# Two-layer transformer block with expert layers: layer 0's expert results stored in sorted order and gathered back per batch, layer 1's norm and routing placed inside its attention

**Profile.** How to read it: one execution, slowest core, us unless ns; L and a number is a source line. 1 busy time by engine, 2 the same in 40 slices (tenths; PEclk the granted TensorE clock), 3 DMA queues, 4 the chain that set the end, 5 groups by cost and what they waited for, 6 DMA issues and landing times.

```text
span 770.8 us, 20792 instructions
## 1 busy us (share of the span) xinstructions
PE 542.4 (70%) x7160; PEld 431.7 (56%) x7161; DVE 401.6 (52%) x1082; ACT 291.6 (38%) x746; POOL 254.2 (33%) x303
## 2 busy tenths in 40 slices
PE   2939538876118358687878787788769999998950
PEld 2827437765008235555555555556548888887840
DVE  6498727773195867383738385876611111111117
ACT  1307604444002134242424243543235555555524
POOL 5065634665650023232333331000003433443430
PEclk9559759998555588697969799979889999999985
DMA  9997123333132000000000000000034444444539
GB/s 231 220 223 116 41 82 114 115 115 114 40 88 104 0 16 30 23 23 22 24 23 23 22 24 16 3 2 3 2 96 161 163 155 155 160 161 155 169 105 282
DMA packets 80938, 69.83 MB, mean 91 GB/s; under 512 B 8452, under 2 KB 66499, under 8 KB 80862
## 3 DMA queue, kind: packets, MB, share of 16 engines
q1 hardware_dynamic: 71696, 55.00, 26.2%
q0 software_dynamic: 6624, 12.70, 5.2%
q10 hardware_dynamic: 2542, 1.08, 0.6%
HBM read 22.66 MB, written 23.22 MB: 60 GB/s over the span
## 4 chain that ended last, share of the span: by engine, by line
PE 30%; issue 23%; SPq 20%; DVE 13%; DMA 6%; ACT 4%; POOL 3%; POOLq 0%; DVEq 0%; ACTq 0%
SPq L1102 5%; PE psum L1374 4%; SPq L1115 4%; SPq L245 4%; SPq L1125 4%; DMA ydram<-arena,g_id 3%; POOL ydram L824 3%; PE psum L1357 2%; PE psum L1339 2%; PE psum L1389 2%; PE psum L1397 2%; PE psum L1429 2%; DMA arena<-ydram 2%; PE psum L1419 2%; PE psum L1144 2%
## 5 line engine op out<-in xcount | busy, mean ns | idle before, releaser
L683 POOL DMA_INDIRECT sorted<-xr_all,slot x96 | 95.8, 998 | 201.2 <-DVE arena L1622 162.7
L1214 POOL DMA_INDIRECT ydram<-arena,f_id x71 | 69.7, 982 | 209.4 <-DVE f_id L1190 190.7
L1175 ACT ACTIVATE arena<-psum,b1T 128x128 f32<-128x128 f32 x284 | 81.2, 368 | 78.3 <-PE psum L1144 72.1
L1198 DVE TENSOR_TENSOR arena<-psum,b_bc 128x128 f32<-128x128 f32 x71 | 20.7, 292 | 145.9 <-PE psum L1155 96.0
L1144 PE MATMUL psum<-arena 128*128 128x128 f32 x568 | 82.6, 290 | 14.5 <-DMA arena<-arena 9.6
L1144 PEld LDWEIGHTS psum<-arena 128*128 128x128 f32 x568 | 71.1, 197 | 27.3 <-issue 19.1
L1155 PE MATMUL psum<-w,arena 128*128 x568 | 81.5, 287 | 0.4 <-issue 0.2
L1155 PEld LDWEIGHTS psum<-w,arena 128*128 128x128 f32 x568 | 69.5, 193 | 4.7 <-issue 1.1
L824 POOL DMA_INDIRECT ydram<-arena,g_id x40 | 43.2, 1080 | 36.4 <-DVE g_id L803 16.5
L1539 ACT ACTIVATE arena<-arena 128x512 f32<-128x512 f32 x32 | 20.2, 631 | 62.2 <-DVE arena L1622 61.7
L1374 PE MATMUL psum<-arena,mix 32*32 32x256 f32 x1024 | 36.8, 427 | 4.6 <-issue 4.0
(11 more groups left out here) (282 smaller groups left out, 1158.0 us busy)
## 6 DMA issues: line engine op xcount, KB each, us to landing
arena<-arena SPq DMA_DIRECT2D x71, 256.0 KB
arena<-ydram SPq DMA_DIRECT2D x24, 256.0 KB, 4.1
arena<-mix SPq DMA_DIRECT2D x40, 128.0 KB
sorted<-pre_row SPq DMA_DIRECT2D x1, 4680.0 KB
arena<-sorted SPq DMA_DIRECT2D x71, 65.0 KB
sorted<-pre_row SPq DMA_DIRECT2D x1, 2600.0 KB, 22.9
arena<-sorted SPq DMA_DIRECT2D x10, 260.0 KB, 3.1
x_all<-in_L_attn_x_dram SPq DMA_DIRECT2D x8, 256.0 KB, 6.9
```

The source lines that it names most:

```text
L683: g.indirect_dma_start(out=dst, out_offset=bass.IndirectOffsetOnAxis(ap=slot[:, choice, t:t + 1], axis=0), in_=xr_all[:, t, :], in_offset= ...
L1175: ins = act.activation(f_hT[rr % 4][:, j * P:(j + 1) * P], psum[:, 2 + rr % 2, j * P:(j + 1) * P], ACT.Relu, bias=b1T[:, bass.ds(e * FC + ...
L1214: g.indirect_dma_start(out=ydram, out_offset=bass.IndirectOffsetOnAxis(ap=f_id[rr][:, :], axis=0), in_=f_y[rr], in_offset=None, bounds_che ...
```

**Starting point.**

- median of 3 runs: 776.9 us (771.33 to 777.01)
- profiled execution, its own time: 772.59 us
- span in the trace: 770.8 us
- PE busy: 542.4 us (70%)
- VectorE (DVE) busy: 401.6 us (52%)
- ScalarE (ACT) busy: 291.6 us (38%)
- GpSimd (POOL) busy: 254.2 us (33%)
- DMA moved: 69.83 MB, mean 91 GB/s
- mean granted TensorE clock: 0.824 of full speed

**Reference program.**

```python
xn = _layernorm(x)
# layer 0: linear attention over the whole batch (16 heads of 8) and one expert of 8 per row
x = x + _L0_attn_ref(xn, ...) + _L0_ffn_ref(xn, router_w, router_b, expert_w, expert_b)
xn = _layernorm(x)
# layer 1: window attention (window 32) + attention to 64 pooled latents, gated; 2 experts of 8 per row
x = x + _L1_attn_ref(xn, ...) + _L1_ffn_ref(xn, gate_w, w1, b1, w2, b2)

def _L0_ffn_ref(x, router_w, router_b, expert_w, expert_b):
    probs = softmax(x @ router_w.T + router_b)
    top1, weights = argmax(probs), max(probs)
    y = (x @ expert_w[top1].T + expert_b[top1])      # 128 -> 128
    return y * weights
```

**Modification.**

- Layer 0's experts: a stage of `states` now takes up to two groups (tables `TURNS` and `WORKS`: groups 0 to 9 in stages 2 to 7). PE reads the expert number itself and takes weights from `weT` and the bias row from `eb_row` in place, the bias as a one-row matmul in front of the product; ScalarE moves the results out of PSUM; SyncE stores them as they stand, in sorted order, with a plain DMA. `sorted0` holds rows without the row number column.
- GpSimd gathers each batch's rows back from `ydram` by the `slot` that the routing computed (`gather_pool`, 4 indirect DMAs a batch).
- The attention's own sum into `x_all` goes from PSUM by VectorE in one step, where ScalarE copied and GpSimd added. Its bias is an f32 one-row matmul, where it was three bf16 parts.
- Second norm: batches 0 and 1 in front of the attention of layer 1; the pairs 2/3 and 4/5 inside its batch 0, 6/7 inside its batch 1. ScalarE scales the rows, where VectorE did. Routing of layer 1: inside batches 1 and 2. The scatters to `sorted1` start at a later point of the attention. One phase boundary fewer.
- The routing matmuls of layer 0 come behind the first feature matmuls. `w2`, `b2` and the prefill of `sorted1` are loaded once the gathers have landed; the attention's constants are set for one buffer at a time.

```diff
-        def group_load(sp, g):
-            ...
-            for j in range(4):
-                e = sp.value_load(expert[0:1, 0, 4 * g + j:4 * g + j + 1], min_val=0, max_val=E - 1)
-                sp.dma_start(g_w[g % 2][:, j, :, :].rearrange("p a c -> p (a c)"),
-                             mix0_e[:, bass.ds(e, 1), :, :].rearrange("p o a c -> p (o a c)")).then_inc(
-                    g_wl[g % 2], 16)
+        def groups_sp(sp):
+            def load(k):
+                if k < NGR:
+                    if k >= 3:
+                        sp.wait_ge(g_xTp, k - 2)
+                    sp.dma_start(g_x[k % 3], s0_v[:, 4 * k:4 * k + 4, :]).then_inc(g_ld[k % 3], 16)
+            sp.wait_ge(s_sc, 16 * NT)
+            for k in range(3):
+                load(k)
+            for k in range(NGR):
+                sp.wait_ge(g_yr, k + 1)
+                sp.dma_start(y0_v[:, 4 * k:4 * k + 4, :], g_y[k % 2]).then_inc(g_st[k % 2], 16)
+                load(k + 3)
-        def group_pool(g, grp):
-            ...
-            for j in range(4):
-                g.indirect_dma_start(out=ydram, out_offset=bass.IndirectOffsetOnAxis(
-                    ap=g_id[r][:, j:j + 1], axis=0), in_=g_y[:, j, :], in_offset=None,
-                    bounds_check=ydram.shape[0] - 1, oob_is_err=False).then_inc(g_sc[r], 16)
+        def group_pe(pe, k):
+            ...
+            for j in range(4):
+                e = pe.value_load(expert[0:1, 0, 4 * k + j:4 * k + j + 1], min_val=0, max_val=E - 1)
+                o = psum[:, 3, j * C:(j + 1) * C]
+                pe.matmul(o, ones_row, eb_row[:, bass.ds(e * C, C)], start=True, stop=False)
+                mm = pe.matmul(o, g_xT[k % 2][:, j * P:(j + 1) * P],
+                               weT[:, bass.ds(e, 1), :].rearrange("p a c -> p (a c)"), start=False, stop=True)
+            mm.then_inc(g_yp, 1)
+        def group_act(act, k):
+            act.wait_ge(g_yp, k + 1)
+            if k >= 2:
+                act.wait_ge(g_st[k % 2], 16 * (k // 2))
+            act.activation(g_y[k % 2].rearrange("p j c -> p (j c)"), psum[:, 3, :], ACT.Copy).then_inc(g_yr, 1)
+        TURNS = [(), (), (0,), (1, 2), (3, 4), (5, 6), (7, 8), (9,), (), ()]
+        WORKS = [(), (), (), (0, 1), (2, 3), (4, 5), (6, 7), (8, 9), (), ()]
+        def gather_pool(g, p):
+            for b in (2 * p, 2 * p + 1):
+                if p >= 2:
+                    g.wait_ge(s_yu, 2 * (p - 1))
+                for t in range(T):
+                    g.indirect_dma_start(out=yl[b % 4][:, t, :], out_offset=None, in_=ydram[0:NT0 * P, :],
+                                         in_offset=bass.IndirectOffsetOnAxis(ap=slot[:, 0, b * T + t:b * T + t + 1],
+                                                                             axis=0),
+                                         bounds_check=NT0 * P - 1, oob_is_err=False).then_inc(s_yl[b % 4], 16)
...
         def attn1_dve(v, ch):
...
             for b in range(B):
...
+                if b == 0:
+                    norm1_statistics(v, ch, 1)
+                if b == 1:
+                    norm1_statistics(v, ch, 3)
+                if b == 2:
+                    route_gates(v, ch, 1)
                 window_softmax(2 * b + 1)
+                if b == 2:
+                    emptied(v, "rt", 0)
+                    route_counts(v, ch, lg[:, :, :], rbef[:, :, :])
+                if b == 0:
+                    norm1_inverses(v, ch, 1)
...
@@ def _(v):
-            group_results(v, (B + 1, 0))
-            phase_end(v, 1)
-            v.wait_ge(s_sc, 16 * NT)
-            v.wait_ge(b_xu, 1 + B)
-            norm_dve(v, 1)
-            phase_end(v, 2)
-            routing_dve(v, 1)
-            v.wait_ge(c_init, 1)
-            attn1_dve(v)
-            phase_end(v, 3)
+            phase_done(v)
+            ch = Chain(v, s_chain)
+            norm1_statistics(v, ch, 0)
+            norm1_inverses(v, ch, 0)
+            v.wait_ge(s_phase, 3)
+            attn1_dve(v, ch)
+            phase_end(v, 2)
```

More of the change, by code:

```diff
@@ L459, in two_deep @@
             stage(eng, (B - 1, 0), None)
-        start_views(8200)
-        yl = [view(T * C).rearrange("p (t c) -> p t c", t=T) for _ in range(2)]
-        s_yl = [sem(f"s_yl{r}") for r in range(2)]
+        s_yl = [sem(f"s_yl{r}") for r in range(4)]
         s_yu = sem("s_yu")
@@ L470, in flat, with variances, inverses, norm0_dve @@
             return a[:, n:n + 1, :].rearrange("p a c -> p (a c)")
-        def norm_dve(v, layer):
-            def statistics(i):
[L475 to L488, removed]
+        def variances(v, ch, i):
+            me, qe, mo, qo = (st_all[:, i * 2 * T:(i + 1) * 2 * T, k] for k in (1, 2, 4, 5))
+            m, rs, q = (a[:, i * 2 * T:(i + 1) * 2 * T] for a in (mean, rstd, nq))
+            ch.after(v.tensor_tensor(m, me, mo, ALU.add))
+            ch.after(v.tensor_tensor(rs, me, mo, ALU.subtract))
+            ch.link(v.tensor_tensor(q, qe, qo, ALU.add))
+            ch.link(v.tensor_tensor(rs, rs, rs, ALU.mult))
+            ch.link(v.scalar_tensor_tensor(out=rs, in0=rs, scalar=C / 4.0, in1=q, op0=ALU.mult, op1=ALU.add))
+            v.tensor_scalar(rs, rs, 1.0 / C, EPS, ALU.mult, ALU.add).then_inc(s_stat, 1)
+        def inverses(v, ch, i):
+            m, rs = (a[:, i * 2 * T:(i + 1) * 2 * T] for a in (mean, rstd))
+            ch.link(v.reciprocal(rs, rs))
+            ch.link(v.scalar_tensor_tensor(out=m, in0=m, scalar=-0.5, in1=rs, op0=ALU.mult, op1=ALU.mult))
+        def norm0_dve(v):
+            ch = Chain(v, s_chain)
+            def statistics(i):
+                for n in range(i * 2 * T, (i + 1) * 2 * T):
+                    if n % T == 0:
                         v.wait_ge(s_x[n // T], 16)
@@ L491, in statistics @@
                 ch.sync()
[L493 to L501, removed]
-            def rows(i):
[L504 to L510, removed]
+                variances(v, ch, i)
+            def rows(i):
+                v.wait_ge(s_root, i + 1)
+                inverses(v, ch, i)
                 for b in (2 * i, 2 * i + 1):
@@ L522, in norm_dve, with norm0_pe @@
                 rows(i - 1)
-                if i == 2 and not layer:
+                if i == 2:
                     setup_dve(v)
             rows(NP2 - 1)
[L526 to L536, removed]
+            ch.restart()
+            setup_dve_bias(v)
+            v.wait_ge(s_lg, B)
+            src = psum[:, 7, 0:NT * E].rearrange("p (t e) -> p t e", t=NT)
+            v.tensor_tensor(lg[:, :, :], src, rb_bc[:, :].unsqueeze(1).to_broadcast([P, NT, E]),
+                            ALU.add).then_inc(s_lgu, 1)
+        def norm0_pe(pe):
             def stage(pe, prev, cur):
@@ L539, in stage @@
                     b = batch(cur)
[L540 to L543, removed]
+                    pe.wait_ge(s_xn, b + 1)
+                    if b >= 2:
+                        pe.wait_ge(s_xT, b - 1)
                     for t in range(T):
@@ L548, in stage @@
                     b = batch(prev)
-                    pe.wait_ge(s_xT, b + (B * layer + 1))
+                    pe.wait_ge(s_xT, b + 1)
                     for t in range(T):
-                        mm = pe.matmul(psum[:, 2, b * (T * E) + t * E:b * (T * E) + (t + 1) * E],
-                                       xnT(b, t * P, (t + 1) * P), rwT[:, layer, :], start=True, stop=True)
+                        mm = pe.matmul(psum[:, 7, b * (T * E) + t * E:b * (T * E) + (t + 1) * E],
+                                       xnT(b, t * P, (t + 1) * P), rwT[:, 0, :], start=True, stop=True)
@@ new lines, in norm1_statistics @@
+        def norm1_statistics(v, ch, i):
+            for b in (2 * i, 2 * i + 1):
+                v.wait_ge(s_yl[b % 4], 64 * (i // 2 + 1))
+                for t in range(T):
+                    n = b * T + t
+                    ch.after(v.scalar_tensor_tensor(out=flat(x_all, n), in0=yl[b % 4][:, t, :],
+                                                    scalar=gate[:, 0, n:n + 1], in1=flat(x_all, n),
+                                                    op0=ALU.mult, op1=ALU.add))
+            ch.sync()
+            v.sem_inc(s_yu, 2)
+            for n in range(i * 2 * T, (i + 1) * 2 * T):
+                ch.after(v.bn_stats(flat(st_all, n), flat(x_all, n)))
+            ch.sync()
+            variances(v, ch, i)
@@ new lines, in norm1_inverses, with norm1_rows @@
+        def norm1_inverses(v, ch, i):
+            v.wait_ge(s_root, NP2 + i + 1)
+            inverses(v, ch, i)
+            v.engine_nop().then_inc(s_rn, 1)
+        def norm1_rows(act, i):
+            act.wait_ge(s_rn, i + 1)
+            for b in (2 * i, 2 * i + 1):
+                for t in range(T):
+                    n = b * T + t
+                    ins = act.activation(xr_all[:, n, 0:C], flat(x_all, n), ACT.Identity, bias=mean[:, n:n + 1],
+                                         scale=rstd[:, n:n + 1])
+                ins.then_inc(s_xn, 1)
```

(151 more changed lines are left out.)

429 lines of the change are left out of this document (223 added, 206 removed).

**Outcome.** Slower: a run takes 15.5% more time than it did.

The kernel after took 897.3 us (median of 10 runs, 889.91 to 899.59), the kernel before 776.4 us (10 runs): 1.155 times the time, interval 1.151 to 1.159. The prediction was 740 us, faster. It is slower by 121 us.

The account below looks back on a forecast made before the run. It took the states part's write-back loop and the serial 57.7 us before the attention's first projection to bound the kernel where the change acts: 776.9 - 17 - 42 + 22 = 740 us, range 718 to 759 us.

Parts of the forecast that it names:

- 17 us gained in the states part: States part: without the write-back loop it ends near 190 us, about 17 us gained, a few from stages not awaiting scatters.
- 42 us gained in front of the attention: Before layer 1's attention: the serial stretch shrinks from 57.7 us to about 16 us, 42 us gained.
- The write-back of each group leaves the chain: States part: groups no longer wait for the previous group's write-back (bias adds 9.7 us apart); PE becomes the bound.
- The states part ends near 190 us, a two-group stage takes 13 to 15 us: States part: estimated from PE busy 41.14 us per 60, with five stages carrying two groups each.
- the added bias matmuls double a group's product of 1.13 us: States part, PE: a bias matmul doubles a group's product of 1.13 us.
- 16 us stay in front of the attention in place of 57.7: Before layer 1's attention: one quarter of the norm, with its gathers and constants, stays serial, about 16 us.
- The gathers did hide behind the last stages: End of the states part: the gathers were forecast to mostly hide behind the last two stages.
- 22 us come back in the attention: Layer 1's attention, first three batches of about 36 us each: inserted norm and routing work loses 22 us.
- the 58 us of PE and VectorE work: Attention's first three batches: some 40 us of VectorE work and 18 us of PE work go in.
- VectorE's idle 40 us: Attention's first three batches: VectorE has some 40 us idle, in pieces between dependent steps.
- My sentence on the other side: Attention queues stall, inserted work costs some 60 us; two-group stages at 18 us gain nothing: about 795 us; slower 0.03.

Follow-up runs that it names:

- dense biases: Kernel after, with the f32 bias matmuls of the states part given 128 rows in place of one: 842.3 us, 1.084 times the kernel before.

**Why the prediction was wrong.**

The main cause of the 121 us is that the biases in layer 0's `states` part (the stages that end its attention and work its experts) became f32 matmuls with a single row: the expert bias four times per group of four tiles, the attention's output bias once per batch. With the same matmuls given 128 rows (the bias on all partitions, times 1/128), nothing else changed, the kernel took 842.3 us in place of 897.3 us: 55 us. The single row cost in two ways, longer matmuls at the same clock and a lower clock. The second cause is the norm and routing placed inside the attention of layer 1: moved in front of it again, with everything else as in the changed kernel, the time was 868.0 us, 29 us less.

The forecast was 17 us gained in the states part, 42 us gained in front of the attention and 22 us lost inside it. Measured, by the spans of the two traces: 65 us lost, 46 us gained, 88 us lost, and 12 us lost in the start, which the forecast did not have. Point by point:

- *The write-back of each group leaves the chain* was right. PE bounds the part now, as forecast: busy 146 of 174.9 us.
- *The states part ends near 190 us, a two-group stage takes 13 to 15 us* was wrong, and this is the step that failed. I let the added bias matmuls double a group's product of 1.13 us and scaled the stage from PE's busy time in the kernel before; neither the rows of a matmul nor the clock stood in that sum. Measured, the biases and products of a group took 3.6 us where it came first in a stage and 5.8 us where it came second, such a stage 25.0 us, and the part ended at 284.7 us, 64.9 us longer than before. With 128 rows in the same matmuls a stage took 17.7 us and the part 125.6 us at a granted clock of 0.86, with one row 174.9 us at 0.61. So 49 of the 64.9 us come from the single row. By my estimate from the rows of both traces some 20 of them are longer matmuls at the same clock (a tile's bias and product took 1.44 us in place of 0.86 at the lower level, 0.83 in place of 0.44 at full clock), and the other 29 the clock, which was at its lower level for longer. The remaining 16 us are the two-group stages themselves: even without any bias matmul the part took 118.0 us, against 110.0 us in the kernel before.
- The Trainium skill, page "TensorE: Matmul & The Clock Gate", Part 1, says that a monitor sets the clock "based on how busy the PE has been recently". By that sentence alone a part in which PE's records fill 83% of the time, where they had filled 62%, should not have had the lower clock; here it had 0.61 where it had had 0.83. A lower clock itself lengthens the records, so these shares alone prove little; the run with 128 rows, with the same number of records and the same columns, busy 74% of the time at 0.86, shows that the rows made the difference.
- *16 us stay in front of the attention in place of 57.7* was right: 11.8 us. The gathers did hide behind the last stages.
- *22 us come back in the attention* was mis-sized, by 66 us: the attention went from 298.7 to 386.7 us. With norm and routing in front of it, it takes 310.5 us, so 76 of the 88 us are the inserted pieces, more than the 58 us of PE and VectorE work that I had counted in. I had set VectorE's idle 40 us against that work. The idle time was not usable: the pieces form a chain from VectorE to ScalarE to PE (sums 2.1, statistics 1.7, scaled rows 3.2, turned rows 1.0, logits 3.6 us in batch 0), and the attention's next step stands behind each of them in its engine's list. The clock is lower as well: 0.66 up to the first sum, 0.87 with the norm in front. My sentence on the other side named this stall, at 60 us, but all slower outcomes together had a chance of 3%. The other 12 us are not separated; the kernel before, with only its scatters of layer 1 started as late as in the changed kernel, took 10 us more in the attention in a single run.
- Not in the prediction at all: the start, 12.2 us longer. With the routing matmuls behind the first feature matmuls PE stood still for 11 us while VectorE worked on the routing; with them in front again, and the loads of layer 1 at the start again, the first product of the states part came 4.5 us earlier. Most of the rest goes with a stop of ScalarE of 8 us at 71 us, in every variant of the changed kernel and with the DMA engines busy only 15% beside it; its cause was not found.
- Nor was what the loads of layer 1 (a prefill of 4.7 MB, 2 MB of weights) do when moved beside the attention: PE twice waited 5 us, in the middle of a series of like matmuls, for nothing that the profile shows. With the start as before the attention's first stretch was 10 us shorter. That these loads hold up PE's instruction stream is likely but only argued; and with the norm in front of the attention the attention took 310.5 us with the loads beside it and 309.9 us without them (the latter with 128-row biases and on the other chip).

With the biases at 128 rows, norm and routing in front, and the start as before, while sorted storing, gathers and in-place weights are kept, the kernel is 2.7% slower than before (1.021 to 1.032). So also the kept part of the idea gains nothing here: it trades a loop with indirect DMAs, 8.1 to 9.7 us per group, for PE work of half a 17.7 us stage.

**What to carry to other kernels.**

A matmul of one row between matmuls of 128 rows is not cheap: here it took 0.72 us where one of 128 rows took 0.43 at the same clock, the product behind it was slowed as much, and the clock around them was lower. Put a bias on all partitions; letting the engine that empties PSUM add it, as the kernel before did, is the other way, which was not tried again here. Price PE work that you add at both levels of the clock, above all where PE is to become the bound. Idle time of an in-order engine is room for added work only if the work is ready when the gap comes and nobody waits behind it; a serial prologue of 45 us was cheaper here than the same work threaded through a pipeline, which cost 76 us.

**What the runs showed that I had not expected.**

- Two kernels with the same matmuls, columns and order, differing in the rows of the bias matmuls alone: PE busy 146.0 or 93.1 us, granted clock 0.61 or 0.86.
- With one row the clock fell to 1.2 GHz while PE was still busy (at 169.6 and 193.5 us), ahead of its wait of 2.2 us; with 128 rows it fell at the end of that wait. It came back inside the next group with dense biases (0.43 to 0.22 us a pair), and with one row once after 14 us of unbroken work and once after 3 us.
- At the same granted clock a pair of records took 0.72 us with one row and 0.43 us with 128, and the 128-row product behind it likewise.
- Moving the scatters of the kernel before by three batches changed the time of single batches to between 30.5 and 51.7 us (clock 0.97 and 0.69), and that of the whole kernel by 4.5 us in one run.
